# Moving the scores, the exponentials and one wait within the software pipeline of a window attention kernel

**Profile.** One profiled execution on the slowest core, in us unless ns is written; L12 is line 12 of the kernel. 1 busy time (PEld: TensorE's weight loads), 2 busy tenths in 40 slices (PEclk: granted clock), 3 DMA queues, 4 the chain that ended last, 5 costly groups with the idle time before them and its releaser, 6 DMA issues.

```text
span 230.0 us, 10094 instructions
## 1 busy us (share of the span) xinstructions
PE 213.9 (93%) x4250; PEld 170.9 (74%) x4250; DVE 196.7 (86%) x403; ACT 156.7 (68%) x340; POOL 44.2 (19%) x94
## 2 busy tenths in 40 slices
PE   7399999889999999999979799999999999999873
PEld 3147834668888888878878688888888888888653
DVE  4798788599999999999996978898889888898860
ACT  2654057675667787768676787788888887788652
POOL 7793624102014003000202020020002000200211
PEclk9979999999999999999999999999999999999999
DMA  6910000000000001000100010001001000100011
GB/s 156 262 28 0 4 0 0 6 0 3 4 3 3 3 6 37 0 4 3 37 4 3 3 37 6 1 0 34 0 0 34 0 0 0 34 0 3 3 50 22
DMA packets 5375, 4.55 MB, mean 20 GB/s; under 512 B 1953, under 2 KB 5250, under 8 KB 5346
## 3 DMA queue, kind: packets, MB, share of 16 engines
q1 hardware_dynamic: 5120, 3.95, 7.0%
q10 hardware_dynamic: 226, 0.19, 0.4%
HBM read 2.56 MB, written 1.57 MB: 18 GB/s over the span
## 4 chain that ended last, share of the span: by engine, by line
PE 72%; DVE 21%; DMA 2%; issue 2%; ACT 1%; POOL 0%; DVEq 0%; POOLq 0%
PE banks L992 10%; PE banks L1007 10%; PE banks L1018 10%; PE banks L973 8%; PE banks L984 8%; PE banks L1035 8%; PE banks L1050 8%; PE banks L761 3%; DMA x_sb<-in_x 2%; DVE score L1443 2%; DVE score L1461 2%; DVE ssum L1447 2%; DVE smax L1450 2%; DVE stats L1379 2%; DVE stats L1180 2%
## 5 line engine op out<-in xcount | busy, mean ns | idle before, releaser
L664 ACT ACTIVATE prob_t<-banks 128x768 f32<-128x768 f32 x32 | 25.9, 810 | 26.0 <-PE banks L1018 26.0
L1443 DVE TENSOR_TENSOR score<-banks,bias 128x768 f32<-128x768 f32 x32 | 30.6, 956 | 12.8 <-PE banks L1007 12.4
L498 POOL TENSOR_TENSOR fin_img<-fin,x 96x96 f32<-96x96 f32 (+2 forms) x28 | 11.9, 455 | 119.4 <-ACT fin L681 119.4
L1018 PE MATMUL banks<-ident,score 128*128 128x128 f32 x192 | 28.0, 282 | 3.7 <-DVE score L1461 3.6
L1461 DVE TENSOR_TENSOR score<-score,sinv 128x768 f32<-128x768 f32 x32 | 30.4, 952 | 0.0
L658 ACT ACTIVATE score<-score 128x768 f32<-128x768 f32 x32 | 26.8, 838 | 5.2 <-DVE score L1457 5.0
L1447 DVE TENSOR_REDUCE ssum<-score 128x12 f32<-128x768 f32 x32 | 30.2, 943 | 0.0
L1450 DVE TENSOR_REDUCE smax<-score 128x12 f32<-128x768 f32 x32 | 30.2, 943 | 0.0
L1457 DVE TENSOR_TENSOR score<-score,smax 128x768 f32<-128x768 f32 x32 | 30.1, 940 | 0.0
L992 PE MATMUL banks<-wqkv_sb,xn 128*128 128x384 f32 x64 | 29.2, 538 | 0.9 <-ACT q_sb L639 0.9
L1050 PEld LDWEIGHTS banks<-o_sb,wout_sb 128*96 128x96 f32 x192 | 24.0, 163 | 8.1 <-issue 4.3
(11 more groups left out here) (158 smaller groups left out, 284.6 us busy)
## 6 DMA issues: line engine op xcount, KB each, us to landing
out<-fin_img SPq DMA_DIRECT2D x7, 192.0 KB, 2.1
x_sb<-in_x SPq DMA_DIRECT2D x3, 384.0 KB, 6.5
wqkv_sb<-in_L_conv_w_qkv SPq DMA_DIRECT2D x1, 432.0 KB, 7.3
x_sb<-in_x SPq DMA_DIRECT2D x2, 192.0 KB, 5.4
bias<-in_L_conv_pos_emb SPq DMA_DIRECT2D x16, 2.0 KB
w_sb<-in_L_conv_W ACTq DMA_DIRECT2D x1, 180.0 KB
wout_sb<-in_L_conv_w_out SPq DMA_DIRECT2D x1, 144.0 KB, 7.2
interp_sb<-in_interp SPq DMA_DIRECT2D x1, 128.0 KB, 6.7
```

Of the source, the lines that this page charges most:

```text
L1018: last = nc.tensor.transpose(into[:, x // HQ, 128 * (x % HQ):128 * (x % HQ) + 128], score[:, u[1], 2 * x:2 * x + 2, :].rearrange("p a b -> ...
L1443: v.tensor_tensor(by_half(fresh), two[1][:, :, 0:HALF].rearrange("p i (a j) -> p i a j", j=WT), bc(bias[:, wn, :].unsqueeze(1).unsqueeze(1 ...
```

**Timings so far.**

- time, median of 3 (lowest, highest): 232.35 us (231.75, 239.05)
- the profiled execution: time, span: 231.66 us, 230.0 us
- PE (TensorE matmul) busy: 213.9 us, 93%
- DVE (VectorE) busy: 196.7 us, 86%
- ACT (ScalarE) busy: 156.7 us, 68%
- mean granted clock of TensorE: 0.993
- the chain that ended last: PE 72%, DVE 21%

**Task.**

```python
def attention(x):                       # x: the group-normalised images
    xs = transpose(roll(x, (-4, -4)), (0, 2, 3, 1))
    q, k, v = split(xs @ w_qkv, 3)      # 96 -> 3 * 384, 12 heads of 32
    q, k, v = map(to_windows, (q, k, v))    # 4 windows of 64 pixels an image
    dots = einsum("bhwid,bhwjd->bhwij", q, k) * 32 ** -0.5
    dots = dots + pos_emb[REL] + masks  # masks on the rolled edges
    attn = softmax(dots, axis=-1)
    out = einsum("bhwij,bhwjd->bhwid", attn, v)
    return roll(transpose(from_windows(out) @ w_out + b_out, (0, 3, 1, 2)), (4, 4))

x = x + clustering(group_norm(x))
x = x + attention(group_norm(x))
```

**Patch.** On TensorE the scores of a unit are formed one step earlier, directly behind the mixing, instead of first in the following step; the scores of unit 2 are now formed ahead of the first step. On ScalarE the exponentials are taken one step earlier too, behind the move of the mixed values and ahead of the move of v. In steps whose t is a Python integer (the unrolled ones) TensorE also waits, ahead of the turning, until the out projection of unit n - 2 has signalled its end; that was the last thing it did in the step before.

```diff
 # ScalarE
             def step(t, w, within=(), late=()):
-                u1, u3, u4, before = later(t, w, 1), later(t, w, 3), later(t, w, 4), later(t, w, -2)
-                if exists(u1):
-                    exps(u1)
+                u2, u3, u4, before = later(t, w, 2), later(t, w, 3), later(t, w, 4), later(t, w, -2)
...
                 move_mixed((t, w))
+                if exists(u2):
+                    exps(u2)
                 if exists(u3):
                     move_v(u3)
...
             act.wait_ge(s_small, 48)
+            exps((0, 1))
...
             late4, late3, late2, late1 = [(PAIRS - 1, w) for w in range(WINDOWS)]
-            exps(late1)
             move_out(late4)
 # TensorE
             def step(t, w, within=(), late=()):
-                u2, u3, before = later(t, w, 2), later(t, w, 3), later(t, w, -1)
-                if exists(u2):
-                    scores(u2)
+                u3, before = later(t, w, 3), later(t, w, -1)
+                if isinstance(t, int):
+
+                    at_least(pe, s_op, count((t, w)) - 1)
                 turn((t, w))
...
                 mix((t, w))
                 if exists(u3):
+                    scores(u3)
                     project_v(u3)
...
             group_vars(1, 1)
+            scores((0, 2))
```

**After the run.** Run time went up by 1.2%.

| | before | after |
|---|---|---|
| median of 5 runs (lowest to highest) | 231.75 us (231.46 to 239.05) | 235.61 us (233.75 to 244.86) |
| the profiled execution: time, span | 231.66 us, 230.0 us | 243.93 us, 242.2 us |
| PE busy | 213.9 us, 93% | 216.3 us, 89% |
| DVE busy | 196.7 us, 86% | 197.7 us, 82% |
| mean granted clock | 0.993 | 0.984 |

The ratio of the times is 1.0121, with a 95% interval of 1.0071 to 1.0171: slower, by 2.8 us on the ratio and 3.9 us on the medians.

The account below looks back on a forecast made before the run. It took TensorE as the limit where the change acts, busy throughout from 150 to 205 us at 5.16 us a window. Terms -0.7 - 0.6 + 0.5 + 0.4 = -0.4 us took 232.35 to 231.9 us, range 230.3 to 234.2.

Parts of the forecast that it names:

- No matmul is added or dropped, so this sum stays.: TensorE from 150 to 205 us: busy all the time, its work for one window stays at 5.16 us.
- The sum itself: TensorE's window: scores 0.86, turn 0.81, q and k 0.67 each, mix 0.66, v 0.84, out 0.65, together 5.16 us.
- TensorE's wait for VectorE that ends at 127.82 us: Behind 116 us: scores come earlier for VectorE, so this stall of 1.2 us shrinks by about 0.7 us.
- The tail: Last scores end 1.5 us earlier, but the last exponentials stand behind the previous window's mixing, about 218.7 us: gain 0.6 us.
- TensorE's added wait for its own last matmul: Turn in 14 unrolled steps: draining costs 0.15 to 0.2 us each, mostly before 116 us; perhaps 0.5 us shows.
- The wait of the scores for k_sb: 16 Fori steps: k_sb ends 2.74 us behind the turn's start, mixing 2.80; 0 to 0.05 us each, say 0.4 us.
- The way to a slower kernel that the prediction named: All 14 drains in full (2.8 us), 0.15 us k_sb bubble in 16 Fori steps (2.4 us): 237.5 us; over 2% slower 0.06.

**Why the prediction was wrong.**

The prediction was 231.9 us, a range of 230.3 to 234.2 and no real change. Measured were 235.61 us against 231.75, slower by 1.2% (0.7 to 1.7%).

**The main cause: TensorE runs out of code.** In the changed order the 48 small matmuls of the mixing and the 48 of the scores follow each other without a pause, and the boundary between two blocks of 256 instructions falls near the end of that stretch. In the five traces of kernels with that order and that boundary, TensorE stood idle 28 times for 0.9 to 2.0 us, each time at an instruction whose number is 193 modulo 256, and each stop ended 1.2 to 1.6 us behind the landing of a 16,384-byte block of code. In the changed kernel's profiled run nine stops are 12.9 us of idle time, and the stretch from the first turn to the last took 179.2 us. With 46 tiny matmuls put at the kernel's start, which moves the boundary by 184 instructions and leaves the order as it is, no stop was left and the stretch took 165.9 us: 13.3 us less, and 1.5 us less than the kernel before (167.4). With 64 of them, which moves the boundary by one whole block, the stops came back and the stretch took 175.3 us. Putting the projection of v between the two groups left no stop either.

So the change without the stops is worth -1.5 us, and the median of the timed runs is +3.9 us (+2.8 by the ratio). Two stops cost 3.5 us in one trace (the change without its added wait, 168.9 against 165.4 us) and 5.5 us in another (171.4 against 165.9 us, part of it at half the clock). An estimate from these: -1.5 plus two stops is +2.0 to +4.0 us. No run at the median was traced, so how many stops that one had is not known. Over nine executions of the changed kernel in two rounds the median was 243.93 us; so 235.61 us is one of the milder outcomes. The Trainium skill, "Runtime: NRT & Kernel Launch", section "Instruction fetch mechanics", says that an engine's instructions are refilled in blocks of 16 KiB, 256 instructions, while it executes, mostly hidden; the traces agree on the size and the distance. In the kernel before the refill was hidden (no such stop in its trace), in the changed one it was not.

**"No matmul is added or dropped, so this sum stays."** This is the step that failed. It took TensorE's time for a step as a sum of groups, 5.16 us, fed by semaphores alone, and put the supply of instructions at nothing. In the first round of the loop, the changed kernel's profiled run took 6.7 to 7.1 us for a step, with a stop in each of the four. The profile before gave no price for a late block, since its "issue" share was 2%. Why the blocks come late in the new order stays open.

**The sum itself** did not stay either, but that error went the other way: where no code is fetched a step took 5.06 us, because the turn behind the out projection took 0.66 us instead of 0.81 behind the scores. Over the 16 loop steps with the boundary moved this gave 1.5 us (81.02 against 82.50).

**TensorE's wait for VectorE that ends at 127.82 us, put at -0.7 us:** the gain did not come. In the same place the wait was still 1.0 to 1.1 us instead of 1.2, and the first 12 steps took 73.4 us instead of 72.75, with and without the added wait. VectorE sets the pace there: it is busy for 69.0 us of that stretch in either kernel. What grew are two of its waits for ScalarE's exponentials of the first block, from 0.3 to 0.6 and from 0.5 to 0.9 us, 0.7 us in all. ScalarE does its work in order, and the attention's exponentials (line 658), now ahead of the move of v (line 654), wait for VectorE's subtraction and hold up what stands behind them (line 600 is the first of the two): it starts 6.7 us behind the first turn instead of 6.4. The kernel before, its first turn at 55.07 us, and the change without the added wait, its first turn at 55.65 us:

```profile
61.49 0.25 ACT L600 ACTIVATE soft<-sim 128x64 f32<-128x64 f32 x1
```

```profile
61.23 0.84 ACT L658 ACTIVATE score<-score 128x768 f32<-128x768 f32 x1 [0.64 <-DVE score L1457]
...
62.35 0.25 ACT L600 ACTIVATE soft<-sim 128x64 f32<-128x64 f32 x1
```

**The tail, put at -0.6 us:** the place was right, the size a little small. From the turn of unit 28 to that of unit 31 it took 12.14 us before, 11.49 with the added wait and 11.15 without it (both with the boundary moved): 1.0 us apart from the wait, which the prediction priced by itself.

**TensorE's added wait for its own last matmul, put at +0.5 us for 14 steps:** the sum was right, in part by luck. With and without the wait, the boundary moved, the stretches differ by 165.92 - 165.35 = 0.57 us. In the first 12 steps it is covered; the two steps behind the loop show it, at 0.22 and 0.28 us and not at the 0.15 to 0.2 that was estimated.

**The wait of the scores for k_sb, put at +0.4 us:** there is no pause between mixing and scores; the scores take 0.90 us instead of 0.86, 0.6 us in 16 steps, which is inside the 5.06.

Without the stops, then, the terms were +0.66 us in the first 12 steps, -1.48 us in the loop and -0.65 us behind it, -1.5 us together, where the prediction had -0.4. Two of its errors, the gain that did not come and the cheaper turn, went opposite ways.

The way to a slower kernel that the prediction named, every added wait shown in full and a pause ahead of the scores for k_sb (237.5 us), is not what happened: without the wait the kernel still took 233.5 us or more, and ahead of the scores there was no pause.

**What to carry to other kernels.**

When a change puts two groups of many small instructions back to back, look whether TensorE still gets its code: gaps named "issue" in the middle of a group, with nothing to wait for, at a constant distance of 256 instructions. They show as a spread of the times, not as one fixed loss, so repeated runs tell more than one trace. A padding of some instructions moves the boundaries, but here it also made the start 12 us later, so a padded kernel has to be compared with a padded one, or stage by stage. A loop whose body runs again, without a block being moved, gives a clean price of the new order, and it can be read in the same trace beside the stopped stretch.

**What the runs showed of the hardware.**

- The DMA of a block of code begins late in some executions: in the kernel before its DMA began 0.44 to 1.02 us behind a boundary; in the changed kernel's traced run first 0.87, then 3.00, then 5.09 us, and TensorE stopped at nine of the next ten boundaries. What makes it late is open; that the changed kernel with ScalarE's exponentials put back had 11 stops (in a run of 253.26 us), with the same order on TensorE, suggests that it is not TensorE's order alone.
- Stops occurred in straight code and in the first round of the Fori loop only. In the kernel before no block of code was moved from 144.73 to 210.57 us, the later rounds of the loop.
- A stop of 1.7 us was followed by 3.4 us at about half the clock (0.54 granted from 152.0 to 155.5 us, 1.2 GHz for most of it). Nine stops of 0.9 to 1.8 us in another run were not (1.00 granted from 52 to 210 us).
- 46 tiny matmuls at the start made the kernel before 13.5 us longer (245.4 against 231.94 us): the granted clock was 0.50 from 15 to 28 us, where it was 0.98 without them, and the first turn came 12.8 us later.
- The turn of six recorded matmuls took 0.81 us behind the scores and 0.66 behind the out projection; the out projection took 0.83 behind the scores and 0.65 behind v. The projection of v took 0.84 behind either group.
